# Self attention of a decoder layer in cycles of two head pairs, with GpSimd's key split and bias sums moved into its loop

## The chip, the cores and the metric

The kernel runs on one core of one Trainium2 chip. The metric is the time of one execution on the device in microseconds. A core has five engines with a queue of instructions each: TensorE (PE; its weight loads are listed as PEld), VectorE (DVE), ScalarE (ACT), GpSimd (POOL) and SyncE (SP), which here only issues transfers. A queue is executed in the order in which it is written; queues wait for each other on semaphores.

## What is computed

A pre-norm decoder layer on x of 2 x 256 tokens and 128 features, in float32:

```
x = x + self_attention(layernorm(x))     # 16 heads of 64; softmax over the axis that the values are summed over
x = x + cross_attention(layernorm(x), context, mask)   # 16 heads of 8, 512 context tokens a batch
x = x + moe(layernorm(x))                # 8 experts, best 2 of them, and a shared one; silu(x Wg) * (x Wu) Wd
```

In self attention, for each head: `pattern = k q^T / 8`, `prob = softmax(pattern, axis=-2)`, `out = prob^T v`, and then the joined heads times Wo.

## The kernel before

**Stages.** Projections of x and of the context come first (a list of items). Then one loop over steps g on every engine: self attention for g = 0 to 15, where a step brings in one pair of heads (a "pair", s = g; pairs 0 to 7 belong to batch 0, pairs 8 to 15 to batch 1), and cross attention from g = 16 on, one head a step. The feed-forward part is last.

**A pair of self attention.** TensorE writes scores into two banks of PSUM (`scores1`, line 723), VectorE takes the minimum of each (`low_scores1`, 1054; scores carry a minus sign), ScalarE makes exponentials and their sums (`exp1`, 545), VectorE reciprocals (1119), GpSimd divides (`divide1`, 445), TensorE transposes into banks 4 and 5 (`turn1`, 751), VectorE copies both banks out (1134), TensorE multiplies with the values into bank 6 (`values1`, 736), ScalarE adds the bias and writes `o1_t` (594), TensorE adds the pair to the out projection (`out_proj1`, 653). In a step g TensorE executes scores of pair g, an out projection, transposes of pair g-2 and values of pair g-3. Pair 15's values come in step 18, so that the end of self attention overlaps with the start of cross attention.

**Between the batches.** Steps 11 to 13 make the residual and the layer norm of batch 0, its cross queries q2, and split these into three bf16 parts (`residual`, `x_hat`, `turn`, `turned`, `q`, `parts`); batch 1 has the same in steps 19 to 24.

**Keys and queries of cross attention.** k2 is float32. It is split into three bf16 parts of 1024 columns (GpSimd, lines 404 to 407, ahead of its loop). SyncE stores these to DRAM (`k2_dram`) and loads them back nine times, 8 partitions at a time, as `k2_stack` of 72 partitions. The three parts of q2 go the same way in three loads of 24 partitions. The first cross scores, `scores2(0)` (line 767), stand at the end of step 15 on TensorE, in front of the transposes of pairs 14 and 15, and wait for both stacks.

**SyncE's queue**, in its order: inputs; wait for the key parts; store of k2_dram; nine loads of k2_stack; wait for the values; feed-forward weights wg, wu (1 MB each, destinations that are free by then), the shared weights and gate_w; wait for the parts of q2 of batch 0; store of q2_dram; three loads of q2_stack; wait for pair 15's values; wd; the same for batch 1; outputs.

Of the kernel before, what the change touches and what calls it, by code (L numbers as in the profile page):

```python
# [48 lines left out]
WARM_UP = 14  # L49
# [64 lines left out]
WO1 = {p + LAG_V + 1: [(0, p)] for p in range(NP)}  # L114
for p in range(NP):
    WO1.setdefault(max(NP + p + LAG_V + 1, 14 + p // 2), []).append((1, p))

# [13 lines left out]
V_BANKS = (5, 6, 7, 4)  # L131
# [13 lines left out]
def build(nc, a, out):  # L145
    with ExitStack() as ctx:
# [66 lines left out]
        k2_parts = prob1_flat[:, PARTS * TK // 2:PARTS * TK].bitcast(BF16).rearrange("p (j t) -> p j t", j=PARTS)  # L213
# [15 lines left out]
        qk_parts = retired("qk_parts", [P, 2, 2, H1 * HD1], F32R)  # L229
        q2_stack = sb("q2_stack", [KSTACK, H2, T], BF16)  # L230
# [68 lines left out]
        s_turn1, s_pt1, s_pv1, s_o1 = map(sem, ("s_turn1", "s_pt1", "s_pv1", "s_o1"))  # L299
# [17 lines left out]
        def _(sp):  # L317
# [3 lines left out]
            load(x_in[:, :, :], a["x"], d_x)  # L321
# [10 lines left out]
            sp.wait_ge(s_kparts, 1)  # L332
# [34 lines left out]
        def _(pool):  # L367
# [40 lines left out]
            pool.wait_ge(d_x, 16)  # L408
            pool.wait_ge(d_bo, 48)
            for c in range(NC_):  # L410
                nc.gpsimd.tensor_tensor(x_bo[:, c, :], x_in[:, c, :], bo1[:, :], ALU.add).then_inc(s_xbo, 1)
# [18 lines left out]
            pool.wait_ge(s_ev["act"], evacuated(index_of("vx", 1))[1])  # L430
            for c in range(B * KC):
                nc.gpsimd.tensor_tensor(v2[:, c, :, 0:HD2], v2[:, c, :, 0:HD2], bv2[:, :, :], ALU.add
                                        ).then_inc(s_v2, 1)
# [14 lines left out]
            for g in range(LAST_G + 2):  # L448
                n = g - N_SELF
                if 1 <= g <= N_SELF:  # L450
                    divide1(g - 1)
                for kind, b, _ in BETWEEN.get(g, ()):
                    if kind == "residual":
                        reciprocal_std(1 + b, b * C, C)
                        add_bo2(b)
                    elif kind == "residual2":
                        reciprocal_std(3 + b, b * C, C)
                    elif kind == "turned2":
                        split_tokens(b)
                if 0 <= n - SPLIT_N < 2 * (NE + 1):  # L460
                    split_weights(n - SPLIT_N)
# [14 lines left out]
        def _(act):  # L476
            act.dma_start(wq1[:, 0:BANK], a["L0_attn_Wq"][:, 0:BANK]).then_inc(d_qk[0][0], 16)
# [72 lines left out]

            def silu_step(i):
# [7 lines left out]
            def values_evac(g):  # L559
                for i, (c, half) in enumerate(V_ITEMS[g]):  # L560
                    if half == 0:
                        act.wait_ge(s_v, len(V_BANKS) * g + i + 1)
                        nc.scalar.copy(v1[:, c, 0:BANK], ps[:, V_BANKS[i], :]).then_inc(s_vev[0], 1)

# [8 lines left out]
            for g in range(LAST_G + 2):  # L573
                n = g - N_SELF
                if g == 0:
                    values_evac(g)
                for what in BETWEEN.get(g, ()):
                    between(what)
                if g < N_SELF:
                    exp1(g)  # L580
                if g == 1:
                    values_evac(g)
# [8 lines left out]
                if 0 <= g - LAG_V < N_SELF:  # L591
                    b, p = divmod(g - LAG_V, NP)
                    act.wait_ge(s_pv1, g - LAG_V + 1)
                    nc.scalar.activation(o1_t[:, b, p, :], ps[:, O_BANK, 0:S], ACT.Identity,
                                         bias=bias1[:, 2, p:p + 1]).then_inc(s_o1, 1)
# [11 lines left out]
        def _(pe):  # L607
# [119 lines left out]

            def values1(s):
                b, p = divmod(s, NP)
                pe.wait_ge(s_pt1, 2 * (s + 1))  # L730
                if s >= 1:
                    pe.wait_ge(s_o1, s)
                for c in range(C):
                    for r in range(2):
                        h = 2 * p + r
                        last = mm(ps[HD1 * r:HD1 * (r + 1), O_BANK, 0:S],  # L736
# [4 lines left out]
            def turn1(s):  # L741
                for r in range(2):
                    pe.wait_ge(s_norm1, 2 * s + r + 1)
                    if s >= 1:
                        pe.wait_ge(s_pt1, 2 * (s - 1) + r + 1)
                    elif r == 0:
                        pe.wait_ge(s_vev[0], NC_)
                        pe.wait_ge(s_vev[1], NC_)
# [48 lines left out]
            def turn2(n):  # L797
                pe.wait_ge(s_exp2, C * (n + 1))
                for half, done, free in ((0, s_turn2a, s_pt2a), (1, s_turn2b, s_pt2b)):
                    if n >= 1:  # L800
                        pe.wait_ge(free, n)
                    else:
                        pe.wait_ge(s_pt1, 2 * N_SELF)
# [7 lines left out]
            def values_of_tokens(g):  # L811

                for i, (c, half) in enumerate(V_ITEMS[g]):
                    if g == 0:
# [3 lines left out]
                        engine, value = evacuated(max(j for j in range(len(ITEMS)) if j % 8 == V_BANKS[i]))  # L818
                        pe.wait_ge(s_ev[engine], value)
                    else:  # L820
                        pe.wait_ge(s_vev[half], 2 * (g - 1) + i // 2 + 1)
                    for j, (xi, wi) in enumerate(BIG_PARTS):
                        last = mm(ps[:, V_BANKS[i], :], xv_parts[:, xi, c * P:(c + 1) * P],  # L823
# [49 lines left out]
            for g in range(LAST_G + 1):  # L873
# [4 lines left out]
                if g < N_SELF:  # L878
                    scores1(g)
                if 1 <= n + 1 < N_CROSS:  # L880
                    scores2(n + 1)
                if g >= 1 and g in V_ITEMS:
                    values_of_tokens(g)
                for b, p in WO1.get(g, ()):
                    out_proj1(b, p)
                for what in BETWEEN.get(g, ()):
                    between(what)
# [4 lines left out]
                if 0 <= g - LAG_V < N_SELF:  # L892
                    values1(g - LAG_V)
# [13 lines left out]
        def _(dve):  # L907
# [27 lines left out]
            dve.wait_ge(d_x, 16)  # L935
# [115 lines left out]
            def low_scores1(s):  # L1051
                for r in range(2):
                    dve.wait_ge(s_score1, 2 * s + r + 1)
                    nc.vector.tensor_reduce(low1[:, s % 2, r, :],  # L1054
                                            ps[:, 2 * (s % 2) + r, :].rearrange("p (c i) -> p c i", c=C),
                                            AX.X, ALU.min).then_inc(s_low1, 1)
# [12 lines left out]
            def values_evac(g):  # L1069
                for i, (c, half) in enumerate(V_ITEMS[g]):  # L1070
                    if half == 1:
                        dve.wait_ge(s_v, len(V_BANKS) * g + i + 1)
                        nc.vector.tensor_copy(v1[:, c, BANK:2 * BANK], ps[:, V_BANKS[i], :]).then_inc(s_vev[1], 1)

# [36 lines left out]

            dve.wait_ge(s_maskadd, 1)
            dve.wait_ge(s_const, 1 + NE)
            for g in range(LAST_G + 1):
                n = g - N_SELF
                if 1 <= g <= N_SELF:
                    for r in range(2):
                        dve.wait_ge(s_exp1, 2 * (g - 1) + r + 1)
                        nc.vector.reciprocal(rec1[:, (g - 1) % 2, r, :], sum1[:, (g - 1) % 2, r, :]  # L1119
                                             ).then_inc(s_rec1, 1)  # L1120
                if g == 0:
# [65 lines left out]
```

## Time and profile before

| | before |
|---|---|
| median of 3 runs | 216.43 us (215.0 to 216.7) |
| profiled execution | 216.21 us |
| its span, first to last instruction | 214.4 us |
| mean granted TensorE clock | 0.99 |

All times below are microseconds from the start of that span unless a unit stands beside them. The remaining 1.8 us lie outside the span. The times of a stretch or group are those of one profiled execution.

### The profile page before, as it was taken

The page shows a single profiled execution, that of the slowest core. Times are in us where ns is not written, and L with a number is a line of the kernel's source. Part 1 is how long each engine was busy: PE and PEld are TensorE (multiplying, and loading weights), DVE is VectorE, ACT ScalarE, POOL GpSimd, SP SyncE. Part 2 cuts the span into 40 slices and gives each one's busy share as a digit, 9 for nine tenths or more (in the row PEclk, how much of TensorE's full clock was granted, in tenths as well). Part 3 has the DMA queues.
Part 4 walks back from the last instruction along what each step waited for, and adds up shares of the span by engine and source line. Part 5 has one row for each costly group of instructions (what it writes and reads, how often), then busy time and mean ns, then how long its engine had stood idle before and what let it go on. Part 6 is the DMA issues. An engine that isn't in the chain of part 4 may idle for free.

```text
span 214.4 us, 4361 instructions
## 1 busy us (share of the span) xinstructions
PE 197.4 (92%) x1556; PEld 149.4 (70%) x1556; DVE 163.5 (76%) x429; ACT 127.7 (60%) x300; POOL 91.8 (43%) x133
## 2 busy tenths in 40 slices
PE   7699997999998996998788999999898999999993
PEld 7388775676765674665545576566576899999993
DVE  1778668877777995768999999998995677458753
ACT  2466457857574655356877989989596532362320
POOL 6599945664646747003999700000120003611422
PEclk9999999999999999699999999999999999999999
DMA  6960748999436115005102300000000000000000
GB/s 164 394 166 3 196 49 100 132 114 100 62 44 199 42 40 111 0 0 181 44 0 84 66 0 3 0 5 0 2 0 3 3 0 2 3 0 28 0 0 24
DMA packets 10732, 12.67 MB, mean 59 GB/s; under 512 B 864, under 2 KB 8544, under 8 KB 10640
## 3 DMA queue, kind: packets, MB, share of 16 engines
q1 hardware_dynamic: 10040, 11.41, 26.7%
q10 hardware_dynamic: 576, 0.80, 1.0%
q8 instruction: 12, 0.20, 0.4%
q0 software_dynamic: 96, 0.20, 0.3%
q14 instruction: 8, 0.07, 0.2%
HBM read 10.96 MB, written 1.44 MB: 58 GB/s over the span
## 4 chain that ended last, share of the span: by engine, by line
PE 74%; DVE 14%; issue 4%; ACT 3%; DMA 2%; POOL 2%; POOLq 0%; DVEq 0%
PE ps L845 12%; PE ps L807 9%; PE ps L736 7%; PE ps L751 7%; PE ps L866 7%; PE ps L723 6%; PE ps L785 6%; PE ps L640 5%; PE ps L767 5%; PE ps L653 4%; DVE q_t L1064 3%; DMA x_in<-in_x 2%; DVE x_hat L931 1%; PE ps L823 1%; DVE prob_t L1137 1%
## 5 line engine op out<-in xcount | busy, mean ns | idle before, releaser
L1064 DVE CUSTOM_DVE_ANT_0 q_t<-ps,mask_add 128x512 f32<-128x512 f32 x64 | 41.3, 682 | 2.2 <-PE ps L767 2.2
L445 POOL TENSOR_TENSOR prob<-prob,rec 128x512 f32<-128x512 f32 x32 | 32.6, 1041 | 23.3 <-DVE rec L1119 23.3
L545 ACT ACTIVATE prob<-ps,low 128x256 f32<-128x256 f32 x64 | 29.5, 475 | 18.4 <-DVE low L1054 18.4
L570 ACT ACTIVATE q_t<-q_t,low 128x512 f32<-128x512 f32 x44 | 29.4, 719 | 10.5 <-DVE low L1064 10.4
L384 POOL TENSOR_TENSOR rstd<-var_eps,minus_half 128x2 f32<-128x2 f32 (+1 forms) x5 | 3.9, 773 | 67.6 <-DVE var_eps L924 67.6
L807 PE MATMUL ps<-ident,q_t 128*128 128x128 f32 x176 | 23.4, 275 | 3.7 <-DVE place_o L1137 1.4
L807 PEld LDWEIGHTS ps<-ident,q_t 128*128 128x128 f32 x176 | 19.9, 141 | 8.9 <-issue 4.2
L1054 DVE TENSOR_REDUCE low<-ps 128x2 f32<-128x512 f32 x32 | 20.5, 682 | 6.3 <-PE ps L723 6.2
L555 ACT ACTIVATE q_t<-ps 128x512 f32<-128x512 f32 x18 | 10.6, 599 | 20.9 <-PE ps L845 20.9
L1134 DVE COPY prob_t<-ps 128x512 f32<-128x512 f32 x32 | 20.6, 681 | 3.0 <-PE ps L751 3.0
L767 PE MATMUL ps<-k_stack,q_stack 72*128 72x512 bf16 x64 | 19.1, 383 | 1.8 <-issue 1.8
L1104 DVE TENSOR_TENSOR q_t<-q_t,ps 128x512 f32<-128x512 f32 x18 | 12.2, 683 | 9.8 <-PE ps L845 5.9
L751 PE MATMUL ps<-ident,prob 128*128 128x128 f32 x128 | 17.7, 283 | 1.8 <-POOL prob L445 1.5
L866 PE MATMUL ps<-wd,q_t 128*128 128x128 f32 x144 | 18.6, 274 | 0.0
L474 POOL TENSOR_TENSOR place_k<-place_k 128x256 f32<-128x256 f32 x14 | 10.3, 735 | 18.8 <-DVE place_k L1088 18.5
L736 PE MATMUL ps<-prob_t,v 128*64 128x256 f32 x128 | 18.1, 406 | 0.0
L723 PE MATMUL ps<-k_t,q_t 64*128 64x256 f32 x128 | 18.1, 401 | 0.0
L866 PEld LDWEIGHTS ps<-wd,q_t 128*128 128x128 f32 x144 | 17.4, 191 | 0.0
L751 PEld LDWEIGHTS ps<-ident,prob 128*128 128x128 f32 x128 | 15.1, 146 | 3.0 <-POOL prob L445 1.9
L723 PEld LDWEIGHTS ps<-k_t,q_t 64*128 64x128 f32 x128 | 11.5, 186 | 6.0 <-issue 4.5
L570 ACT ACTIVATE place_k<-q_t,low 128x512 f32<-128x512 f32 x20 | 13.4, 716 | 1.9 <-DVE low L1064 1.8
L545 ACT ACTIVATION_READ_ACCUMULATOR prob<-ps,low 128x1 f32 x64 | 13.1, 205 | 0.0
(165 smaller groups left out, 419.9 us busy)
## 6 DMA issues: line engine op xcount, KB each, us to landing
k_stack<-k_dram SPq DMA_DIRECT2D x9, 256.0 KB
q_stack<-q_dram SPq DMA_DIRECT2D x6, 192.0 KB
wg<-in_L_ffn_w_gate SPq DMA_DIRECT2D x1, 1024.0 KB, 24.4
wu<-in_L_ffn_w_up SPq DMA_DIRECT2D x1, 1024.0 KB, 35.3
k_dram<-prob SPq DMA_DIRECT2D x1, 768.0 KB, 3.6
w_in<-in_L_attn_Wq ACTq DMA_DIRECT2D x2, 256.0 KB, 5.3
context<-in_ctx SPq DMA_DIRECT2D x1, 512.0 KB, 6.3
w_in<-in_L_attn_Wv SPq DMA_DIRECT2D x1, 512.0 KB, 7.2
```

The source lines that it names most:

```text
L445: nc.gpsimd.tensor_tensor(pr, pr, rec1[:, s % 2, r, :].unsqueeze(2).to_broadcast([P, C, S]), ALU.mult).then_inc(s_norm1, 1)
L545: e = nc.scalar.activation(prob1[:, s % 3, r, c * S:(c + 1) * S], ps[:, 2 * (s % 2) + r, c * S:(c + 1) * S], ACT.Exp, bias=low1[:, s % 2, ...
L570: nc.scalar.activation(prob2[n % 3][:, c, :], score2[n % 2][:, c, :], ACT.Exp, bias=low2[:, n % 2, c:c + 1], scale=-1.0).then_inc(s_exp2, 1)
L723: last = mm(ps[:, 2 * (s % 2) + r, c * S:(c + 1) * S], q1_t[rows, p, b * S + c * P:b * S + (c + 1) * P], k1_t[rows, p, b * S:(b + 1) * S], ...
L736: last = mm(ps[HD1 * r:HD1 * (r + 1), O_BANK, 0:S], v1[:, b * C + c, h * HD1:(h + 1) * HD1], prob1_t[:, s % 2, r, c * S:(c + 1) * S], star ...
L751: last = turn(ps[:, PT_BANK + r, i * S + c * P:i * S + (c + 1) * P], prob1[:, s % 3, r, c * S + i * P:c * S + (i + 1) * P], ident[:, :])
L767: mm(ps[:, 2 * (n % 2) + c, :], q2_stack[:, h, t:t + P], k2_stack[:, h, b * SK:(b + 1) * SK], start=True, stop=True).then_inc(s_score2, 1)
L807: last = turn(ps[:, PT_BANK + half, k2 * S + c * P:k2 * S + (c + 1) * P], prob2[n % 3][:, c, kc * P:(kc + 1) * P], ident[:, :])
L845: last = mm(ps[:, bank, f * S:(f + 1) * S], w_parts[which][e][wi][:, f * P:(f + 1) * P], x_parts[b][xi][:, :], start=j == 0, stop=j == len ...
L866: last = mm(ps[:, 4 + j % 2, c * P:(c + 1) * P], hid[j % 3][:, f, c * P:(c + 1) * P], wd[:, e, f, :], start=f == 0, stop=f == FC - 1)
L1064: nc.vector.tensor_tensor_reduce(out=score2[n % 2][:, c, :], in0=ps[:, 2 * (n % 2) + c, :], in1=mask_add[:, c, :], scale=1.0, scalar=3e38, ...
L1134: nc.vector.tensor_copy(prob1_t[:, g % 2, r, :], ps[:, PT_BANK + r, :]).then_inc(s_pt1, 1)
```

## The change

1. Self attention runs in cycles of two pairs (even g). TensorE: scores of pairs g and g+1, transposes of g-2, out projections of two pairs, transposes of g-1, values of g-2 and g-1. VectorE: both minima of g, first minimum of g+1, copy of pair g-2's first bank, second minimum of g+1, reciprocals of g, both copies of g-1, reciprocals of g+1. ScalarE takes the copy of pair g-2's second bank, between the exponentials of g and g+1, and both outputs at the end. The value product alternates between banks 6 and 4.
2. The values of the tokens' second half are computed after the scores of pair 1, in banks 4 to 7.
3. GpSimd's key split is cut into eight steps of 512 columns, one behind the division of each of pairs 0 to 7; SyncE waits for the last of them. The bias sums of x move behind the divisions of pairs 8 and 9, those of v2 to steps 14 to 17. The key parts get memory of their own, and `exp1` no longer waits for their store.
4. x is loaded in two halves, one by SyncE and one by ScalarE. The layer norm of batch 0 moves from step 11 into the cycle of step 12. TensorE has 17 warm-up matmuls instead of 14.

```diff
-WARM_UP = 14
+WARM_UP = 17
...
-    11: [("residual", 0, 0), ("x_hat", 0, 0)],
-    12: [("turn", 0, 0), ("turned", 0, 0)],
-    13: [("q", 0, 0), ("parts", 0, 0)],
+    11: [("residual", 0, 0)],
+    12: [("x_hat", 0, 0), ("turn", 0, 0), ("turned", 0, 0), ("q", 0, 0), ("parts", 0, 0)],
...
+def cycle(g):
+
+    return g % 2 == 0 and g <= N_SELF
...
-        k2_parts = prob1_flat[:, PARTS * TK // 2:PARTS * TK].bitcast(BF16).rearrange("p (j t) -> p j t", j=PARTS)
...
+        k2_parts = retired("k2_parts", [P, PARTS, TK], BF16)[:, :, :]
...
-            load(x_in[:, :, :], a["x"], d_x)
+            load(x_in[:, 0:C, :], a["x"][:, 0:C, :], d_x)
...
-            sp.wait_ge(s_kparts, 1)
+            sp.wait_ge(s_kparts, 2)
...
-            pool.wait_ge(s_ev["act"], evacuated(index_of("kx", 1))[1])
-            link(nc.gpsimd.tensor_copy(k2_parts[:, 0, :], k2_t))
-            link(nc.gpsimd.tensor_tensor(k2_rest, k2_t, k2_parts[:, 0, :], ALU.subtract))
-            link(nc.gpsimd.tensor_copy(k2_parts[:, 1, :], k2_rest))
-            nc.gpsimd.tensor_tensor(k2_parts[:, 2, :], k2_rest, k2_parts[:, 1, :], ALU.subtract).then_inc(s_kparts, 1)
...
+            def split_keys2(step):
+
+                half, part = divmod(step, 4)
+                cols = slice(half * BANK, (half + 1) * BANK)
+                full, rest_ = k2_t[:, cols], k2_rest[:, cols]
+                if step == 0:
+                    pool.wait_ge(s_ev["act"], evacuated(index_of("kx", 1))[1])
+                    pool.wait_ge(s_item, len(ITEMS))
...
+                else:
+                    nc.gpsimd.tensor_tensor(k2_parts[:, 2, cols], rest_, k2_parts[:, 1, cols], ALU.subtract
+                                            ).then_inc(s_kparts, 1)
...
-                if 1 <= g <= N_SELF:
-                    divide1(g - 1)
+                if g < N_SELF:
+                    divide1(g)
+                if g < 8:
+                    split_keys2(g)
+                elif g < 8 + B:
+                    add_bo1(g - 8)
+                elif 14 <= g < 14 + KC:
+                    add_bv2(B * (g - 14), B)
...
+            act.dma_start(x_in[:, C:NC_, :], a["x"][:, C:NC_, :]).then_inc(d_x, 16)
...
-                    if s == 1 and r == 1:
-                        act.wait_ge(d_kdram, 16)
...
+                if cycle(g):
+                    if g < N_SELF:
+                        exp1(g)
+                    if g == 0:
+                        values_evac(1, 0)
+                        values_evac(1, 1)
+                    if g >= 2:
+                        probs_evac(g - 2, 1)
+                    for what in BETWEEN.get(g, ()):
+                        between(what)
+                    if g < N_SELF:
+                        exp1(g + 1)
+                    if g >= 2:
+                        outputs1(g - 2)
+                        outputs1(g - 1)
...
-                if g < N_SELF:
+                if cycle(g) and g < N_SELF:
                     scores1(g)
+                    scores1(g + 1)
                 if 1 <= n + 1 < N_CROSS:
                     scores2(n + 1)
-                if g >= 1 and g in V_ITEMS:
-                    values_of_tokens(g)
+                if g == 0:
+                    values_of_tokens(1)
+                if cycle(g) and g >= 2:
+                    turn1(g - 2)
                 for b, p in WO1.get(g, ()):
                     out_proj1(b, p)
                 for what in BETWEEN.get(g, ()):
-                    between(what)
-                if 0 <= g - LAG_T < N_SELF:
-                    turn1(g - LAG_T)
+                    if not (cycle(g) and what[0] == "q"):
+                        between(what)
+                if cycle(g) and g >= 2:
+                    turn1(g - 1)
...
-                if 0 <= g - LAG_V < N_SELF:
-                    values1(g - LAG_V)
+                if cycle(g) and g >= 2:
+                    values1(g - 2)
+                    values1(g - 1)
...
+                if cycle(g) and g < N_SELF:
                     for r in range(2):
...
+                        low_scores1(g, r)
+                    for what in BETWEEN.get(g, ()):
+                        if what[0] == "x_hat":
+                            between(what)
+                    low_scores1(g + 1, 0)
+                    if g >= 2:
+                        probs_evac(g - 2, 0)
+                    low_scores1(g + 1, 1)
+                    if g == 0:
+                        values_evac(1, 0)
+                    reciprocals1(g)
+                    if g == 0:
+                        values_evac(1, 1)
+                    if g >= 2:
+                        probs_evac(g - 1, 0)
+                        probs_evac(g - 1, 1)
+                    reciprocals1(g + 1)
```

## Rows read from the trace of the kernel before

**Rows 1.** Parts 1 and 4 of the page: busy time, share, instructions; chain by engine.
```profile
PE 197.4 (92%) x1556; PEld 149.4 (70%) x1556; DVE 163.5 (76%) x429; ACT 127.7 (60%) x300; POOL 91.8 (43%) x133
...
PE 74%; DVE 14%; issue 4%; ACT 3%; DMA 2%; POOL 2%; POOLq 0%; DVEq 0%
```

**Rows 2.** Chain in order of time, one pair (start us, us, what).
```profile
56.64 1.07 PE ps L723 x8
57.71 0.64 PE ps L653 x4
58.35 0.87 PE ps L751 x8
59.22 1.01 PE ps L736 x8
```

**Rows 3.** Part 5 of the page (busy us, mean ns of one, idle before).
```profile
L445 POOL TENSOR_TENSOR prob<-prob,rec 128x512 f32<-128x512 f32 x32 | 32.6, 1041 | 23.3 <-DVE rec L1119 23.3
L545 ACT ACTIVATE prob<-ps,low 128x256 f32<-128x256 f32 x64 | 29.5, 475 | 18.4 <-DVE low L1054 18.4
...
L1054 DVE TENSOR_REDUCE low<-ps 128x2 f32<-128x512 f32 x32 | 20.5, 682 | 6.3 <-PE ps L723 6.2
...
L1134 DVE COPY prob_t<-ps 128x512 f32<-128x512 f32 x32 | 20.6, 681 | 3.0 <-PE ps L751 3.0
...
L545 ACT ACTIVATION_READ_ACCUMULATOR prob<-ps,low 128x1 f32 x64 | 13.1, 205 | 0.0
```

**Rows 4.** Chain in order of time, residual of batch 0, then steps 15 and 18.
```profile
68.39 0.89 DVE x_hat L931 x2
69.28 0.61 DVE prob_t L1134
...
70.03 1.23 PE ps L751 x8
...
83.95 1.76 issue
...
95.16 0.87 PE ps L807 x8
```

**Rows 5.** Timeline of SyncE's queue (start us, us at the issue).
```profile
21.46 0.38 SPq L319 DMA_DIRECT2D k_dram<-prob  x1
25.07 3.20 SPq L319 DMA_DIRECT2D k_stack<-k_dram  x9
...
32.22 10.91 SPq L319 DMA_DIRECT2D wu<-in_L_ffn_w_up  x1
43.17 22.12 SPq L319 DMA_DIRECT2D wg<-in_L_ffn_ws_gate  x1
...
65.81 1.32 SPq L319 DMA_DIRECT2D gate_w<-in_L_ffn_gate_w  x1
76.65 0.38 SPq L319 DMA_DIRECT2D q_dram<-q_parts  x1
78.72 2.49 SPq L319 DMA_DIRECT2D q_stack<-q_dram  x3
```

**Rows 6.** Part 6 of the page (count, KB each, us from issue to landing).
```profile
k_stack<-k_dram SPq DMA_DIRECT2D x9, 256.0 KB
...
gate_w<-in_L_ffn_gate_w SPq DMA_DIRECT2D x1, 4.0 KB, 6.9
```

**Rows 7.** DMA from 55 to 60 us; stretch 58 to 62 us (last: clock, DMA share, GB/s).
```profile
DMA packets 22, 0.36 MB, mean 72 GB/s; under 512 B 11, under 2 KB 11, under 8 KB 11
...
58.00:62.00 4.00, 4.00 (x34) 2.94 (x33) 3.12 (x8) 2.30 (x9) 2.44 (x3) 1.00 0.51 66
```

**Rows 8.** Timeline of GpSimd: two steps of the key split; division of pair 7.
```profile
15.62 2.47 POOL L405 TENSOR_TENSOR context<-context,prob 128x1024 f32<-128x1024 f32 x1
...
19.27 2.16 POOL L407 TENSOR_TENSOR prob<-context,prob 128x1024 bf16<-128x1024 f32 x1
...
53.16 2.04 POOL L445 TENSOR_TENSOR prob<-prob,rec 128x512 f32<-128x512 f32 x2 [1.56 <-DVE rec L1119]
```

**Rows 9.** Stretch of 2 us behind TensorE's stand (third last: granted clock).
```profile
88.00:90.00 2.00, 2.00 (x11) 1.26 (x11) 1.76 (x3) 0.20 (x1) 0.00 (x0) 0.50 0.00 0
```

More of the change, by code:

```diff
@@ L427, in split_weights, with add_bv2 @@
                 split((wg, wu)[which][:, e, :], [t[:, :] for t in w_parts[which][e]]).then_inc(s_wparts, 1)
[L430 to L433, printed above, removed]
+            def add_bv2(first, count):
+                pool.wait_ge(s_ev["act"], evacuated(index_of("vx", 1))[1])
+                pool.wait_ge(d_bo, 48)
+                for c in range(first, first + count):
+                    nc.gpsimd.tensor_tensor(v2[:, c, :, 0:HD2], v2[:, c, :, 0:HD2], bv2[:, :, :], ALU.add
+                                            ).then_inc(s_v2, 1)
             def add_bo2(b):
@@ L549, in exp1, with probs_evac, outputs1 @@
                     e.then_inc(s_exp1, 1)
+            def probs_evac(s, r):
+                act.wait_ge(s_turn1, 2 * s + r + 1)
+                nc.scalar.copy(prob1_t[:, s % 2, r, :], ps[:, PT_BANK + r, :]).then_inc(s_pt1a, 1)
+            def outputs1(s):
+                b, p = divmod(s, NP)
+                act.wait_ge(s_pv1, s + 1)
+                nc.scalar.activation(o1_t[:, b, p, :], ps[:, O1_BANK[s % 2], 0:S], ACT.Identity,
+                                     bias=bias1[:, 2, p:p + 1]).then_inc(s_o1, 1)
             def silu_step(i):
@@ L557, in silu_step, with values_evac @@
                     between(what)
[L559 to L563, printed above, removed]
+            def values_evac(g, chunk):
+                i = 2 * chunk
+                act.wait_ge(s_v, NC_ * g + i + 1)
+                nc.scalar.copy(v1[:, V_ITEMS[g][i][0], 0:BANK], ps[:, V_BANKS[g][i], :]).then_inc(s_vev[0], 1)
             def exp2(n):
@@ L575, in _ @@
                 if g == 0:
[L576 to L582 removed]
+                    values_evac(0, 0)
+                    values_evac(0, 1)
+                if cycle(g):
[13 more added lines that the diff above has]
+                        outputs1(g - 1)
+                else:
+                    for what in BETWEEN.get(g, ()):
+                        between(what)
                 if n in O_READY:
@@ L744, in turn1 @@
                     if s >= 1:
[L745 to L748, printed above, removed]
+                        copied(s - 1, r)
+                        if s % 2 == 0 and r == 0:
+                            pe.wait_ge(s_o1, s)
+                    else:
+                        pe.wait_ge(s_vev[r], 3)
                     for c in range(C):
@@ L816, in values_of_tokens @@
                             pe.wait_ge(s_vparts, 1)
-                        engine, value = evacuated(max(j for j in range(len(ITEMS)) if j % 8 == V_BANKS[i]))
+                        engine, value = evacuated(max(j for j in range(len(ITEMS)) if j % 8 == V_BANKS[0][i]))
                         pe.wait_ge(s_ev[engine], value)
                     else:
-                        pe.wait_ge(s_vev[half], 2 * (g - 1) + i // 2 + 1)
+                        earlier = V_BANKS[0].index(V_BANKS[1][i])
+                        pe.wait_ge(s_vev[earlier % 2], earlier // 2 + 1)
                     for j, (xi, wi) in enumerate(BIG_PARTS):
-                        last = mm(ps[:, V_BANKS[i], :], xv_parts[:, xi, c * P:(c + 1) * P],
+                        last = mm(ps[:, V_BANKS[g][i], :], xv_parts[:, xi, c * P:(c + 1) * P],
                                   wv1_parts[:, wi, half * BANK:(half + 1) * BANK],
@@ L1067, in low_scores2, with values_evac @@
                                                    ).then_inc(s_low2, 1)
[L1069 to L1073, printed above, removed]
+            def values_evac(g, chunk):
+                i = 2 * chunk + 1
+                dve.wait_ge(s_v, NC_ * g + i + 1)
+                nc.vector.tensor_copy(v1[:, V_ITEMS[g][i][0], BANK:2 * BANK], ps[:, V_BANKS[g][i], :]
+                                      ).then_inc(s_vev[1], 1)
             def bank_y(i):
```

106 lines of the change are left out of this document (64 added, 42 removed).

## The prediction

> **What bounds the kernel now.** I read the page first. TensorE is busy 92% of the span and carries 74% of the chain that ended last [rows 1], so the kernel pays for TensorE's work and for the few places where TensorE waits. The chain in order of time then shows one steady pair of self attention: scores 1.07 us, out projection 0.64, transposes 0.87, value product 1.01, together 3.59 us, with no gap [rows 2]. The grouped rows of the page say how far the other engines are from that. For one pair VectorE has two minima and two copies of 0.68 us, 2.73 in all; ScalarE has four exponentials of 0.475 with four reads of 0.205, 2.72 at most, and an output copy; GpSimd has two divisions of 1.04, 2.08 [rows 3]. Nobody but TensorE is near 3.59.
>
> The chain leaves TensorE at two places of this stage [rows 4]. After pair 11's scores it goes through VectorE's residual, statistics and x_hat, and the copy queued behind them, and returns to the transposes at 70.03. At TensorE's own pace the scores of pair 12 end at 56.64 + 3 x 3.6 + 1.07 = 68.5 and only two short transposes follow, so about 1.2 us are lost. Then at 83.95 TensorE stands 1.76 us in front of the first cross scores (line 767), which start at 85.71. Those need three things: the softmax banks, the stacked queries and the stacked keys.
>
> The last view is SyncE's queue in order of time [rows 5]. SyncE is one queue and does everything in written order. The key parts are stored at 21.46, and at 25.07 nine k_stack loads are issued. The next big loads are then stuck at their issue: wu's issue takes 10.91 us and that of the shared gate weights 22.12, until 65.29. Only then come gate_w at 65.81, the query store at 76.65 and the q_stack loads at 78.72. These last loads are what TensorE waits for at 85.71: 6.99 us after their issue.
>
> **How long k_stack takes.** Each of the nine loads has 8 rows, 256 KB, so 32 KB a row [rows 6]. In 5 us of the middle, 22 packets carry 0.36 MB, half of them tiny: 11 packets of 32 KB. From 58 to 62 us the mean busy share of the 16 DMA engines is 0.51 at 66 GB/s, which is eight engines full and eight empty [rows 7]. 2.36 MB at 66 GB/s is 36 us; the release of the stuck issue at 65.29, 40.2 us after k_stack's first, gives the same from outside. I take 40.2 for "k_stack issued" to "queue free again". The keys are thus ready at 65.3 and needed at 85.7: 20 us of cover, invisible in the chain.
>
> The Trainium skill (DMA: Bandwidth & Descriptors, "Why a DMA increments its semaphore by 16 and not by 1") says that a DMA from SyncE is spread over the largest count up to 16 that divides its slowest dimension, always the lowest numbered engines. Eight rows would so share the same eight engines every time, and the share of 0.51 agrees.
>
> **The change, part by part.**
>
> *The key split on GpSimd (large loss).* Before, the split runs in one piece and ends at 21.43 [rows 8]. Now it is eight half-size steps, one behind the division of each of pairs 0 to 7, and SyncE waits for the last. The steps themselves are cheap: the two subtractions of 1024 columns took 2.47 and 2.16, so a half step is at most 1.24, and a cycle of two pairs costs GpSimd 2 x 2.08 + 2 x 1.24 = 6.6 us, under TensorE's 7.2. So it does not slow the divisions, but it cannot end before pair 7 is divided. Before, that division ran 53.16 to 55.20 [rows 8]. In the new order I lay the cycle of pairs 6 and 7 out, from the start of its scores: first minimum at 1.1; three minima, a copy and a minimum, 3.4, to 4.5; reciprocals of pair 6, division 4.6 to 6.7; a split step of a copy, some 0.6; division of pair 7, whose exponentials ended at 6.1, 7.3 to 9.3; last split step 1.08 (half of 2.16), to 10.4. In the old order the scores of pair 6 began at 45.84 (pair 9's at 56.64, less three times 3.60 [rows 2]); I add 0.7, since in the first cycle the copy of pair 0 queues behind three minima. That gives 46.5 + 10.4 = 56.9. Both sides: 55.20 + 1.08 = 56.3 if the last division comes no later than now, 58.5 if the start-up costs 2.3.
>
> From there the row times of SyncE's queue are moved as they are [rows 5]:
> - store of the key parts, 21.46 to 25.07: 3.6, so k_stack is issued at 60.5;
> - k_stack and the stuck issues, 40.2: queue free at 100.7;
> - gate_w, issued 0.52 later, lands 6.9 after that [rows 6], 7.4: 108.1. The eight full engines work off their share of wg and wu in this time, and everything issued later lies behind it;
> - the query store is issued at about 102.5, since its data have been there since about 77. Alone, it took 2.07 until the next issue. Behind the weights it adds between 0 and 2.07; most of it is already queued, I take 0.9: 109.0;
> - q_stack loads to first cross scores, 6.99: 116.0.
>
> So line 767 starts at 116.0 instead of 85.71: 30.3 us later. TensorE executes in order, and what it has left of self attention (pairs 14 and 15) is written behind this wait; nothing fills the hole.
>
> The Trainium skill (same page, "Queues, rings and completion order") states that on each DMA engine the descriptors of one issuing queue are consumed in ring order. That speaks against this change, as it puts the query store behind the weights; by it the sum is the 116.0 above.
>
> *Cycles of two pairs (nothing, behind the hole).* VectorE gets 4 minima, 3 copies and 4 reciprocals, 4.8 us and some tenths; ScalarE 8 exponentials with reads (5.4 at most), one copy and two outputs, under 7.2; TensorE keeps its 7.18 with fewer changes of kind, at best some tenths less. The last copy of a cycle comes at about 6.0 and the last value product fills 6.1 to 7.1, so the cycle stays at 7.0 to 7.2. Over seven cycles that is 0 to 1.5 us of gain, but all of it ends up in the hole. The same holds for the residual of batch 0: x_hat now sits between two minima, so the cycle of pairs 12 and 13 takes about 8.1. It holds for x in halves too (256 KB in two queues, a few tenths), for three more warm-up matmuls while x is still under way, and for the bias sums moved to later turns of GpSimd, whose queue has 0.6 us of slack a cycle.
>
> *After the hole.* The value product of pair 13 is done before it, not behind it: -1.0 [rows 2]. ScalarE now does both outputs ahead of the first cross exponential, which starts about 8.7 us after line 767's first matmul; the first cross transposes come at about +10.2, where they stood 9.45 behind it (95.16 against 85.71 [rows 4]): +0.7. TensorE's clock was at 0.50 in part of the 5 us behind the short stand before [rows 9]; that is the 1.2 GHz level, it stretched the transposes and value products, and it comes again behind the long one, so no difference.
>
> Sum: 30.3 - 1.0 + 0.7 = 30.0. The profiled execution took 216.21 us (span 214.4 and 1.8 around it), so 246.2; the median of the runs shown is 216.43, 0.2 higher, inside their spread.
>
> **The rivals.**
> - *Only the keys gate, chance 0.08.* If the query store slipped past wg and wu, the cross scores would start when k_stack has landed, 100.7: 15.0 later, 216.2 + 15.0 - 0.3 = 230.9. For it: half of the DMA engines idle at that time. Against it: SyncE itself is stuck until 65.29 in the issue of the weights [rows 5].
> - *The keys come in time, chance 0.07; not slower.* The place is k_stack. It decides if store and loads take under 85.7 - 56.9 = 28.8 us instead of 43.8 and the queries are not held up. Then TensorE reaches line 767 at about 84.4, waits for the queries until about 85.7 as now, and gains the 1.0 of pair 13: 215. Against it: 66 GB/s with nothing else on those engines. The Trainium skill (same page, "Bandwidth" and "Anatomy of one DMA") has a fit of 2 us plus the bytes at 436 GB/s, by which 2.36 MB would take 7.4 us and this rival would win; the rows show a sixth of that rate.
> - *Later still, chance 0.12.* The first cycles run at 8 us rather than 7.2, as TensorE waits for the copies that lie behind minima: each us there moves the split and all behind it, 3 cycles and a longer start give 3 to 5 us; or the weights' remainder adds up with the queries instead of overlapping: 250 to 256.
>
> **How the numbers follow.** The main case has 0.73. Its own terms: split 56.3 to 58.5, k_stack 38 to 42, remainder of the weights 4 to 9, query path 7 to 9, tail -1.3 to +1. Taken together 240 to 251. To leave no more than 2 in 10 out on both sides I give 237 to 251.5. About 1% is what a measurement of this kernel can tell from no change; faster than that 0.03, within 0.04, slower 0.93, the first two out of the second rival.
>
> **What would show it.** After: the key store at about 57 in SyncE's queue, k_stack at 60.5, the stuck issue ending near 101, the query store near 102.5; a stand of TensorE of about 30 us in front of line 767, ended by DMA; the cycle before it at 7.0 to 7.2 us; the stretch from line 767 to the end 128 to 129 us, as before. The prediction is wrong if k_stack runs faster when it has no other traffic beside it, or if the query store lands well before gate_w.

## The result and the profile after

| | before | after |
|---|---|---|
| median | 215.72 us (4 runs) | 244.09 us (243.79 to 244.42, 4 runs) |
| span of the profiled execution | 214.4 us | 242.0 us |
| mean granted TensorE clock in it | 0.99 | 0.936 |

The changed kernel takes 1.132 times as long (95% interval 1.125 to 1.139). Here and below a median is that of all executions of a kernel, while a ratio leaves out those in which the chip was in its slower state. The loss of 27.6 us between the spans is one hole. The chain in order of time shows how it comes about (start, length in us, what), first from the cycle of pairs 6 and 7 to the key store, then the hole:

```profile
46.19 1.07 PE ps L770 x8
...
50.58 1.46 POOL prob L470 x2
52.04 0.52 issue
52.56 0.62 POOL k_parts L425
53.18 0.07 issue
53.25 2.04 POOL prob L470 x2
55.29 1.13 POOL k_parts L427
56.42 0.02 issue
56.43 3.80 DMA k_dram<-k_parts
...
63.87 36.08 DMA k_stack<-k_dram
99.95 13.07 issue
113.02 1.86 PE ps L830 x4
```

Before, no instruction of the key path stood in the chain. Now it runs through GpSimd's divisions and split steps (470, 425, 427), the store and the nine loads. TensorE's waits (us in total, times, longest) have one new entry, where [rows 4] had 1.76 us:

```profile
PE ps L830 <- issue: 28.9, 1, 28.9
```

SyncE's queue in order of time is the counterpart of [rows 5]:

```profile
56.43 0.38 SPq L327 DMA_DIRECT2D k_dram<-k_parts  x1
60.25 3.91 SPq L327 DMA_DIRECT2D k_stack<-k_dram  x9
64.21 0.41 SPq L327 DMA_DIRECT2D wg<-in_L_ffn_w_gate  x1
64.66 13.96 SPq L327 DMA_DIRECT2D wu<-in_L_ffn_w_up  x1
78.66 21.09 SPq L327 DMA_DIRECT2D wg<-in_L_ffn_ws_gate  x1
99.79 0.43 SPq L327 DMA_DIRECT2D wu<-in_L_ffn_ws_up  x1
100.27 0.52 SPq L327 DMA_DIRECT2D gate_w<-in_L_ffn_gate_w  x1
100.83 0.43 SPq L327 DMA_DIRECT2D q_dram<-q_parts  x1
106.65 2.49 SPq L327 DMA_DIRECT2D q_stack<-q_dram  x3
```

The reader sees the same stuck issue as before (21.09 us where it was 22.12), 34.5 us later. The query store, whose data were complete at 77.3, is issued at 100.83, and the q_stack loads start only when it has landed, at 106.65.

Behind the hole TensorE's clock was at half, the 1.2 GHz level. Stretches of the changed kernel (from:to, length, busy time of PE, PEld, DVE, ACT, POOL; the last three numbers are granted clock, DMA share, GB/s):

```profile
85.00:95.00 10.00, 0.00 (x0) 0.00 (x0) 0.00 (x0) 0.00 (x0) 2.74 (x7) 0.66 0.76 91
113.00:115.00 2.00, 1.98 (x6) 0.98 (x7) 1.31 (x4) 0.00 (x0) 0.00 (x0) 0.50 0.00 0
119.00:121.00 2.00, 1.98 (x17) 1.17 (x17) 1.87 (x5) 0.41 (x1) 0.00 (x0) 1.00 0.00 0
```

In what follows, T is the start of the first cross scores (line 767 before, 830 after), and the tail is the span less T. T is the first start in a row such as this one of the k_stack tile, of the changed kernel:

```profile
L830 PE MATMUL ps<-k_stack,q_stack x64: 377/381/634, 113.0 to 185.2; 72*128 72x512 bf16 x64
```

### The profile page after: what moved, and what is told of

Read it like the earlier page. It is cut to its first block, busy times and chain, and to the rows that moved or that the text cites. A ratio compares the mean times of both kernels' runs of the same rounds, so it can differ in the third digit from the quotient of the medians.

```text
span 242.0 us, 4421 instructions
## 1 busy us (share of the span) xinstructions
PE 199.3 (82%) x1562; PEld 154.1 (64%) x1562; DVE 159.3 (66%) x421; ACT 131.7 (54%) x308; POOL 91.2 (38%) x137
## 4 chain that ended last, share of the span: by engine, by line
PE 52%; DMA 19%; DVE 12%; issue 8%; ACT 3%; POOL 2%; SPq 1%; ACTq 0%; POOLq 0%; DVEq 0%
DMA k_stack<-k_dram 15%; PE ps L910 11%; PE ps L871 8%; PE ps L931 6%; PE ps L848 5%; PE ps L687 5%; PE ps L830 5%; DVE q_t L1136 3%; PE ps L814 3%; DMA biases<-in_biases 3%; PE ps L798 2%; PE ps L770 2%; PE ps L888 2%; DVE low L1126 2%; DMA k_dram<-k_parts 2%
## 5 line engine op out<-in xcount | busy, mean ns | idle before, releaser
L830 PE MATMUL ps<-k_stack,q_stack 72*128 72x512 bf16 x64 | 19.8, 398 | 28.9 <-issue 28.9
L470 POOL TENSOR_TENSOR prob<-prob,rec 128x512 f32<-128x512 f32 x32 | 32.8, 1047 | 27.2 <-DVE rec L1189 26.8
L830 PEld LDWEIGHTS ps<-k_stack,q_stack 72*128 72x128 bf16 x64 | 4.8, 99 | 38.3 <-issue 37.0
L583 ACT COPY prob_t<-ps 128x512 f32<-128x512 f32 x8 | 4.8, 594 | 33.0 <-PE ps L814 33.0
L814 PE MATMUL ps<-ident,prob 128*128 128x128 f32 x128 | 19.4, 291 | 2.1 <-DVE prob_t L1193 2.1
L1193 DVE COPY prob_t<-ps 128x512 f32<-128x512 f32 x24 | 15.9, 687 | 4.2 <-PE ps L814 3.5
L798 PE MATMUL ps<-prob_t,v 128*64 128x256 f32 x128 | 16.3, 389 | 0.0
L770 PEld LDWEIGHTS ps<-k_t,q_t 64*128 64x128 f32 x128 | 13.4, 186 | 4.1 <-issue 3.0
```

Of the source, the lines that this page charges most:

```text
L470: nc.gpsimd.tensor_tensor(pr, pr, rec1[:, s % 2, r, :].unsqueeze(2).to_broadcast([P, C, S]), ALU.mult).then_inc(s_norm1, 1)
L770: last = mm(ps[:, 2 * (s % 2) + r, c * S:(c + 1) * S], q1_t[rows, p, b * S + c * P:b * S + (c + 1) * P], k1_t[rows, p, b * S:(b + 1) * S], ...
L798: last = mm(ps[HD1 * r:HD1 * (r + 1), O1_BANK[s % 2], 0:S], v1[:, b * C + c, h * HD1:(h + 1) * HD1], prob1_t[:, s % 2, r, c * S:(c + 1) * ...
L814: last = turn(ps[:, PT_BANK + r, i * S + c * P:i * S + (c + 1) * P], prob1[:, s % 3, r, c * S + i * P:c * S + (i + 1) * P], ident[:, :])
L830: mm(ps[:, 2 * (n % 2) + c, :], q2_stack[:, h, t:t + P], k2_stack[:, h, b * SK:(b + 1) * SK], start=True, stop=True).then_inc(s_score2, 1)
```

## The experiments

Each kernel was run beside the kernel before on the same chip; ratios are to that.

### The split alone: undone, and done alone

The first kernel is the changed one with GpSimd's split in front of its loop again (the key parts are in their old memory, and `exp1` waits for their store as it did):

```diff
                 if step == 0:
                     pool.wait_ge(s_ev["act"], evacuated(index_of("kx", 1))[1])
-                    pool.wait_ge(s_item, len(ITEMS))
...
+            for step in range(8):
+                split_keys2(step)
...
-                if g < 8:
-                    split_keys2(g)
-                elif g < 8 + B:
+                if 8 <= g < 8 + B:
```

> The changed kernel with one part undone: GpSimd's key split runs in front of its loop again, its parts in their old memory, with the old wait of the second exponential of pair 1. Everything else of the change stays. Theory (the late split alone costs the time): the key store is issued at about 22, k_stack is in by 65, the first cross scores wait only for the queries and start at 85 to 86.5; span about 214, 215 to 216.5 us on the device, so within 1% of the kernel before. Rival (the cycles of two pairs or the moved bias sums cost something themselves): the cross scores start later than 88 although k_stack is in, and the time stays above 219 us.

Measured: 214.29 us against 214.40, ratio 0.999 (0.996 to 1.002); the time is 0.7 us below the expected range, which was set out from a kernel before at 216 us and not at the 214.40 measured beside it. T is 86.3 and the wait in front of it 2.2 us. With the late split gone, the loss is gone.

The second is the kernel before with only the late split:

```diff
                 if 1 <= g <= N_SELF:
                     divide1(g - 1)
+                    if g <= 8:
+                        split_keys2(g - 1)
```

> The kernel before with only this part of the change: the key split in eight steps behind the divisions of pairs 0 to 7, parts in memory of their own, SyncE waits for the last. Steps of one pair, bias sums and x as before. Theory: the last split step ends at about 56.5 (pair 7's division ends at 55.2 before), k_stack is issued at 60.3, the first cross scores start at about 113, and the time is 243 to 246 us, the whole loss of the change. If the cycles of two pairs had a share in the loss, this kernel would stay below 240.

Measured: 246.53 us, ratio 1.147 (1.141 to 1.152), 0.5 us above the expected range. T is 114.6. So one part of the change makes the whole loss, with or without cycles of two pairs. The cycles do not share in it.

### The weights between keys and queries

```diff
-            sp.wait_ge(s_v, NC_ * 2)
-            load(wg[:, 0:NE, :], a["L0_ffn_w_gate"].rearrange("e d f -> d e f"), d_ffn)
-            load(wu[:, 0:NE, :], a["L0_ffn_w_up"].rearrange("e d f -> d e f"), d_ffn)
...
                 if b == 0:
+                    sp.wait_ge(s_v, NC_ * 2)
+                    load(wg[:, 0:NE, :], a["L0_ffn_w_gate"].rearrange("e d f -> d e f"), d_ffn)
+                    load(wu[:, 0:NE, :], a["L0_ffn_w_up"].rearrange("e d f -> d e f"), d_ffn)
...
```

> The changed kernel with SyncE's feed-forward weights (wg, wu, the shared ones, gate_w) issued behind the query loads of batch 0 instead of ahead of them. The split stays late. Theory of the queue in order: the queries no longer lie behind the weights but still behind k_stack on the eight full engines, so the query store lands at about 100 instead of 106.6 and the cross scores start at 106 to 107.5; 237 to 238.5 us. If only the keys gate once the weights are out of the way: start at about 100, 231 us. If the weights' remainder is no term at all: still 244 us.

Measured: 237.97 us, ratio 1.105 (1.099 to 1.112). SyncE's queue of this kernel:

```profile
61.18 3.12 SPq L327 DMA_DIRECT2D k_stack<-k_dram  x9
78.28 0.40 SPq L327 DMA_DIRECT2D q_dram<-q_parts  x1
100.08 2.48 SPq L327 DMA_DIRECT2D q_stack<-q_dram  x3
```

The query store is issued at 78.28, and 192 KB take until 100.08 to land. By the packet records the last row of k_stack is through at 98.7, 37.6 us after the issue of the first. T is 106.8. The queries wait behind the keys in the DMA engines themselves, not only behind SyncE's stuck issue; the weights add another 6 us to T (7 us if counted from the key store, which came 1 us later here). This is the order that the prediction took from "Queues, rings and completion order" of the Trainium skill (DMA: Bandwidth & Descriptors), and the trace agrees.

### Is it the run of 32 KB?

```diff
-        k2_dram = nc.dram_tensor("k2_dram", [PARTS, D, TK], BF16, kind="Internal").ap()
+        k2_dram = nc.dram_tensor("k2_dram", [PARTS, D, TK + 64], BF16, kind="Internal").ap()
```

(and both transfers use the first TK columns)

> The changed kernel with 64 unused columns behind each row of the key parts in DRAM, so that the part of a head is a run of 2 KB instead of 16 heads in one run of 32 KB. Same bytes, same nine loads of 8 rows. If the rate of k_stack is set by the eight engines or the eight rows alone, it stays at 66 GB/s, 4.3 us a row: k_stack done at about 100, 244 us. If it is set by the length of one run (a row of 32 KB in one piece), the same loads take well under 30 us, the stuck issue ends before 90, and the time falls below 235 us.

Measured: 245.99 us, ratio 1.146 (1.141 to 1.151); the stuck issue ends at 103.6 (99.75 with long runs). Short runs do not help: the length of a run is not the limit.

### The engines, or the partitions they write?

First, 24 rows a load (so that every key part still meets every query part, q_stack now comes in nine loads of 8 rows):

```diff
-            for j in range(PARTS):
-                for i in range(PARTS):
-                    r = (j * PARTS + i) * HD2
-                    load(k2_stack[r:r + HD2, :, :], k2_dram[j].rearrange("(d h) t -> d h t", d=HD2), d_kstack)
+            for j in range(PARTS):
+                r = j * PARTS * HD2
+                load(k2_stack[r:r + PARTS * HD2, :, :], k2_dram.rearrange("i (d h) t -> (i d) h t", d=HD2), d_kstack)
```

> The changed kernel with k_stack in three loads of 24 rows instead of nine of 8; to pair every key part with every query part, q2_stack is now loaded in nine loads of 8 rows instead of three of 24. Same bytes, split still late. Theory (each engine carries whole rows one behind another at 4.3 us a row, and only as many engines work as divide the rows): 24 rows go to 12 engines, 6 rows each in all instead of 9, so k_stack takes 26 us instead of 39.5 and is in at about 86.5; the queries follow at 95 to 101 instead of 113; 226 to 232 us. Rival (the memory side gives 66 GB/s however many engines take part): k_stack still takes 36 us or more, 241 to 246 us.

Measured: 230.62 us, ratio 1.069 (1.061 to 1.076), as the theory said, T 97.5. But the theory was too small: by the packet records, in which twelve rows are under way at a time, the 72 rows were through in 15.8 us, not 26, and one row took 2.6 us where it had taken 4.2. More engines alone would not make a single row faster. So a second kernel kept eight rows a load, and with them eight engines, and only moved the rows apart (q_stack follows in nine loads with its rows apart too):

```diff
-                    r = (j * PARTS + i) * HD2
-                    load(k2_stack[r:r + HD2, :, :], k2_dram[j].rearrange("(d h) t -> d h t", d=HD2), d_kstack)
+                    r = j * PARTS + i
+                    load(k2_stack[r:KSTACK:PARTS * PARTS, :, :], k2_dram[j].rearrange("(d h) t -> d h t", d=HD2), d_kstack)
```

> The changed kernel (split late) with the rows of both stacks in another order: load (j, i) of k_stack writes the 8 partitions j*3+i, +9, +18, ... +63 instead of 8 neighbours, and q2_stack is loaded the same way in nine loads of 8 rows. Eight rows and so eight engines per load as before, same bytes, same runs of 32 KB; only the distance of the partitions differs. In the experiment with 24 rows the 32 KB packets took 2.6 us instead of 4.2 although each engine still carried one row at a time. Theory (partitions that lie side by side share a way into the memory; 8 neighbours are 2 such groups): with rows apart a packet takes 1.2 to 2.6 us, k_stack 12 to 23 us, and the cross scores start at 90 to 99; 220 to 230 us. Rival (8 engines are the limit): packets stay at 4.2 us, k_stack at 38; with nine query loads instead of three the time is 244 to 249 us.

Measured: 223.68 us, ratio 1.042 (1.035 to 1.050), T 93.3. One row of 32 KB now took 1.3 us, where it took 4.2 side by side, and in both kernels the packet records have eight rows under way at a time. What is read from DRAM, and in which order, did not change; so the difference lies in the place that is written.

The last kernel has the rows apart and the weights behind the queries.

> As the kernel with the rows apart, and the feed-forward weights issued behind the query loads of batch 0. If the rows apart bring k_stack in within 23 us of its issue at 60.3, the keys are there at 72 to 83, the queries are alone in the queue at 77.3, and the cross scores wait only for them, 86 to 90: 214.5 to 219 us, the loss of the late split gone with the split still late. If the rows apart change nothing, the queries lie behind k_stack, start about 106 to 108, 237 to 240 us.

Measured: 218.01 us (214.88 to 218.86) against 214.75, ratio 1.008 (1.003 to 1.014), T 87.8. The medians differ by 3.3 us. Here k_stack has the DMA engines for itself, so that the views show it plainly: first DMA from 60 to 76 us, then stretches of it (last two numbers: DMA share, GB/s).

```profile
DMA packets 145, 2.38 MB, mean 148 GB/s; under 512 B 72, under 2 KB 72, under 8 KB 72
...
64.00:67.00 3.00, 3.00 (x28) 2.02 (x26) 2.59 (x8) 2.93 (x12) 2.27 (x3) 1.00 0.53 218
67.00:70.00 3.00, 3.00 (x26) 2.31 (x23) 2.90 (x8) 1.06 (x4) 2.90 (x5) 1.00 0.43 186
70.00:73.00 3.00, 1.74 (x14) 1.29 (x13) 2.92 (x8) 3.00 (x13) 0.71 (x3) 1.00 0.59 251
73.00:76.00 3.00, 3.00 (x26) 1.81 (x26) 2.93 (x7) 1.86 (x7) 3.00 (x4) 1.00 0.03 5
```

All of k_stack, 2.36 MB, is issued from 60.53 on and done by 74.2 (12.1 us from its first packet to the end of its last), at a busy share of the engines near one half as in [rows 7], but at 186 to 251 GB/s instead of 66. The split is as late as in the changed kernel, and about nine tenths of the loss are gone.

### How the time follows the split

```diff
-                if g < 8:
-                    split_keys2(g)
+                if g < 4:
+                    split_keys2(2 * g)
+                    split_keys2(2 * g + 1)
...
```

> The changed kernel with two split steps behind each of the divisions of pairs 0 to 3 instead of one behind each of pairs 0 to 7. The split then ends at about 43.5 to 45, some 12 us earlier than 56.4. Theory (the time is the end of the split plus a fixed path of 56.6 us to the first cross scores and 129 us behind them): cross scores at 100 to 101.5, 231 to 233 us. If something else held the cross scores, the time would fall by clearly less than the split is earlier.

Measured: 235.37 us, ratio 1.091 (1.084 to 1.097), T 106.7; 2.4 us above the range. The split ended later than expected, at 46.69, because divisions and steps together fill GpSimd:

```profile
43.84 1.04 POOL L470 TENSOR_TENSOR prob<-prob,rec 128x512 f32<-128x512 f32 x1
44.82 0.61 POOL L425 CAST k_parts<-context 128x512 bf16<-128x512 f32 x1
45.52 1.16 POOL L427 TENSOR_TENSOR k_parts<-context,k_parts 128x512 bf16<-128x512 f32 x1
46.63 2.04 POOL L470 TENSOR_TENSOR prob<-prob,rec 128x512 f32<-128x512 f32 x2
```

For a split 9.7 us earlier the median fell by 8.7: nearly one for one. The path behind it took 60.0 here and 56.6 in the changed kernel, so it is fixed only to within some 3 us. The execution that was profiled here, 236.98 us, is the slowest of the four.

### What the clock costs behind the hole

```diff
+DUMMY = 124
...
                 if n + 1 == 0:
+                    for _ in range(DUMMY):
+                        mm(ps[:, PT_BANK + 1, 0:P], ident[:, :], ident[:, :], start=True, stop=True)
                     scores2(0)
```

> The changed kernel with 124 matmuls of no use (128 columns, results never read) in front of the first cross scores, about 27 us of TensorE work in the 29 us hole. The start of the cross scores at 113 is set by DMA and does not move. It prices the clock: in the changed kernel TensorE runs at 1.2 GHz from 113 to 119. If this costs half of that stretch, the time falls by 2.5 to 3 us to 241 to 241.5. If the stretch is bound by other engines, less than 1 us.

Measured: 240.36 us, ratio 1.117 (1.110 to 1.124), 0.6 us below the expected range. T was expected to stay and came 1.2 us earlier, since the whole key path did (key store at 55.77); the clock is therefore priced by the tail and not by the time. The stretches of this kernel, in the hole and behind it:

```profile
90.00:100.00 10.00, 10.00 (x92) 10.00 (x92) 0.00 (x0) 0.00 (x0) 0.00 (x0) 1.00 0.50 113
111.80:114.00 2.20, 2.20 (x17) 1.77 (x18) 1.79 (x5) 0.27 (x1) 0.00 (x0) 1.00 0.00 0
```

The clock stays at full speed, and the tail is 237.9 - 111.8 = 126.1 us instead of 242.0 - 113.0 = 129.0. The half clock behind the hole cost 2.9 us by this one pair of executions.

### Where the gain of the cycles went

With the split early, the cycles should have been free to gain, and did not. TensorE reached the border at 84.1 and stood for 2.2 us. This kernel, with the early split too, fills that stand:

```diff
-                if 1 <= n + 1 < N_CROSS:
+                if 2 <= n + 1 < N_CROSS:
                     scores2(n + 1)
...
+                if g == N_SELF:
+                    scores2(0)
+                    scores2(1)
                 if cycle(g) and g >= 2:
                     turn1(g - 1)
...
-                if n + 1 == 0:
-                    scores2(0)
```

> The split early as in the first experiment, and TensorE's order at the border changed: the first two cross scores stand behind the transposes of pair 14 and the out projections of step 16 instead of in front of them. This fills the 2.2 us in which TensorE stood in front of the first cross scores with 1.9 us of work that is ready. Theory (that stand, and the half clock that follows it, are what the cycles of two pairs failed to turn into time): the cross scores still start at about 86.3, but with 1.9 us more done, and the clock stays high, which cost 1.7 us before; span 208.5 to 210, ratio to the kernel before 0.975 to 0.985. Rival (the pipeline of cross attention, VectorE above all, sets the pace from there on, so that what TensorE has done earlier is not asked for): the span stays at 212 to 212.5, ratio 0.995 or more.

Measured: 215.04 us against 214.95, ratio 1.000 (0.996 to 1.004). The theory fell and the rival held. The stand in front of the cross scores is gone, but two thirds of it stand behind them now, where the transposes wait for VectorE's copy (line 1196), which comes after two reductions of the cross scores:

```profile
88.05 1.17 PE L816 MATMUL ps<-ident,prob 128*128 128x128 f32 x8 [1.45 <-DVE prob_t L1196]
```

The clock does not explain the result. With the split early it stayed at 1.00 from 86 to 92, so the stand had not brought it down; here it fell, at 89 and again at 99, yet the executions with a mean clock of 0.998 or more took 213.8 to 214.9 us, and such executions of the kernel before 214.2 to 215.0. The chain from 95 us on is VectorE's (line 1139 is the reduction of the cross scores):

```profile
98.88 0.68 DVE q_t L1139
...
101.15 0.68 DVE prob L1235
101.83 0.60 DVE q_t L1139
```

From 86 to 114 us VectorE is busy 23.64 of 28 us before, 24.86 with the split early and 24.27 here. By this chain the stretch, which holds the layer norm of batch 1 and its queries, ends when VectorE is through, and what TensorE has done earlier waits there. No run changed VectorE's work in it, so this is read from the traces and not tested.

The second thing that took from the cycles is the query split of batch 0: with the split of the keys early the query store is issued at 77.26, where it was at 76.65 before, and T is 86.3 instead of 85.7. Its five instructions on VectorE took 3.5 us in the changed kernel where they had taken 2.0. First the kernel before, then the changed one:

```profile
75.08 0.29 DVE L941 CAST q_parts<-q_t 128x256 bf16<-128x256 f32 x1
75.41 0.43 DVE L942 TENSOR_TENSOR q_rest<-q_t,q_parts 128x256 f32<-128x256 f32 x1
75.87 0.29 DVE L943 CAST q_parts<-q_rest 128x256 bf16<-128x256 f32 x1
```

```profile
74.65 1.15 DVE L1015 TENSOR_TENSOR q_rest<-q_t,q_parts 128x256 f32<-128x256 f32 x1
75.83 1.01 DVE L1016 CAST q_parts<-q_rest 128x256 bf16<-128x256 f32 x1
76.88 0.43 DVE L1017 TENSOR_TENSOR q_parts<-q_rest,q_parts 128x256 bf16<-128x256 f32 x1
```

GpSimd divides from 72.42 to 76.69 in the changed kernel; the last subtraction, behind that, is fast again. The kernel that tests it is the one with the split early and one wait more:

```diff
                 elif kind == "parts":
                     dve.wait_ge(s_q2ps, b + 1)
+                    if b == 0:
+                        dve.wait_ge(s_norm1, 2 * 14)
```

> The kernel of the first experiment (split early) with one wait added: VectorE starts the split of batch 0's queries only when GpSimd has divided pair 13. In the changed kernel and in the first experiment this split runs beside GpSimd's divisions, and its first subtraction takes 1.15 us and its second cast 1.02 us, where before they took 0.43 and 0.29 beside an idle GpSimd. Theory (VectorE is slowed by GpSimd's work at the same time): with the wait the subtraction takes 0.43 to 0.5 and the cast 0.29 to 0.35, the five instructions 2.0 us instead of 3.4. Rival (the order or the addresses of the change slow them): they stay at 1.15 and 1.02. The time is no test here: the parts are ready at about 78.7 instead of 77.2, and the first cross scores come about 1.5 us later.

Measured (one execution, 220.16 us beside 217.56): with GpSimd idle the same instructions are fast.

```profile
82.02 0.43 DVE L1017 TENSOR_TENSOR q_rest<-q_t,q_parts 128x256 f32<-128x256 f32 x1
82.48 0.29 DVE L1018 CAST q_parts<-q_rest 128x256 bf16<-128x256 f32 x1
```

## Why the prediction was right, and where it was not

The direction, the place and the size were right: 246.2 predicted, 244.1 measured. Step by step:

- **End of the split.** Predicted 56.9, measured 56.42. The cycle of pairs 6 and 7 began at 46.19 (predicted 46.5), and GpSimd's order in it was the one laid out. Cycles took 6.96 us, just under 7.0 to 7.2 (that of pairs 2 and 3, in the start-up, 7.7), and the cycle with x_hat 66.99 to 75.12, 8.1 as predicted.
- **Key store and k_stack.** Predicted 3.6 and 40.2, measured 3.8 and 39.5 (60.25 to 99.75).
- **Remainder of the weights and query store.** This is the term that was too large: predicted 8.3 us (100.7 to 109.0), measured 6.9 (99.75 to 106.65). gate_w landed 6.0 us after its issue, not 6.9, and the query store added 0.4, not 0.9. That 0.9 had been a guess between 0 and 2.07. The store was issued at 100.83, not 102.5, since gate_w's issue took 0.52 us and not 1.32.
- **q_stack.** Predicted 6.99, measured 6.4. T was thus 113.0 instead of 116.0, and the wait 28.9. Of these 3.0 us, 2.0 come from the weights' remainder and the query path; up to T all terms but the key store were too large, so little of the error cancelled.
- **Behind the hole.** Predicted a tail of 128.4, measured 129.0. The step "no difference" for the clock failed in size. The half clock lasted until 119, about 6 us behind T, where it had lasted about 3.4 us in the kernel before. It cost 2.9 us by the experiment. Why the tail grew by only 0.3 us nevertheless was not separated; the part that the half clock had cost before, and the earlier finish of pair 13, are the candidates.
- **Why k_stack is slow.** The number was right, its reason only half. The prediction read the share of 0.51 as eight engines at their limit. Eight engines it was, but their limit was the place they wrote to: eight engines carried a row in 1.3 us once the rows lay apart. Nothing in the forecast hung on this, but the remedy does.
- **The rivals.** "Only the keys gate" fell with the third kernel: the queries wait behind the keys even when SyncE is free. "The keys come in time" became true only in the kernel with the rows apart and the weights behind, with k_stack in 12 us; it then ended at 218 us, not 215, since T was 87.8: the nine query loads took 6.14 us to issue, three took 2.49.
- **The gain of the cycles.** Predicted 0 to 1.5 us, all in the hole. With the hole gone it was still nothing that could be measured, ratio 0.999. The cycle is 0.2 us shorter, but the query split beside GpSimd's divisions and VectorE's pace from 86 us on use it up, as far as the traces tell. How much each of the two takes was not separated.

No version was found that beats the kernel before.

## What to carry to other kernels

A step that leaves an engine's start-up for a place inside its loop takes everything behind it along: here a split of 7 us, whose own cost was nothing, carried a store, nine loads and 2 MB of weights some 35 us later and the query transfer behind them 24 to 28 us, and only 20 us of cover were there. Before moving such a step, follow its result through the DMA queue to the first instruction that waits for it, and write down the slack; the chain of waits of the old kernel does not show it. Where a transfer fills only a part of the partitions, count the neighbourhoods that it writes as well as the engines that carry it.

## What the runs showed of the hardware

- Loads to 8 neighbouring partitions moved 62 to 66 GB/s in all, to 24 neighbours about 149, to 8 partitions nine apart 186 to 251 in stretches of 3 us; 2.36 MB took 38, 15.8 and 12.1 us. The Trainium skill (SBUF — State Buffer, "Door 1: The DMA port swizzle") gives the way in as ports shared by four neighbours, at 27.2 GB/s each: 2 ports for the first case, 6 for the second, 8 for the third, which makes estimates of 54, 163 and 218 GB/s. The runs agree in order and roughly in size; the first case is 15 to 22% above its estimate.
- A transfer of 192 KB on SyncE's queue took 21.8 us to land when it stood behind k_stack, at a busy share of the engines of 0.46; in the kernel before it took 2.07 us until the next issue.
- VectorE's subtraction of 256 columns from two SBUF operands took 1.15 us and its cast 1.01 beside a GpSimd division, 0.43 and 0.29 without one; making VectorE wait for GpSimd's end restored both. The Trainium skill (SBUF — State Buffer, "Who interferes with whom") has a pair of ports that these two engines share and that one of them holds for a whole instruction. Both delays, 0.72 us each, are shorter than one division of 1.04, as a wait for the rest of a running one would be; the two casts differ, though, as the first cast of the same split took 0.29 beside the same divisions.
- After a stand of 29 us TensorE stayed at 1.2 GHz (granted clock 0.50) for about 6 us of work; kept busy through the stand, it stayed at 2.4 GHz (1.00).
